# A decoder kernel: order of the powers and constant copies, place of the cell's scaled copies, and fills and a table load in front of the wide block

**Profile.** One profiled execution on the slowest core, in us unless ns is written; L12 is line 12 of the kernel. 1 busy time (PEld: TensorE's weight loads), 2 busy tenths in 40 slices (PEclk: granted clock), 3 DMA queues, 4 the chain that ended last, 5 costly groups with the idle time before them and its releaser, 6 DMA issues. The chain is left out here.

```text
span 488.1 us, 10731 instructions
## 1 busy us (share of the span) xinstructions
PE 416.2 (85%) x4186; PEld 287.2 (59%) x4186; DVE 345.9 (71%) x752; ACT 287.9 (59%) x502; POOL 185.6 (38%) x150
## 2 busy tenths in 40 slices
PE   2999789988947677989997879789969999999991
PEld 1466325565634554777776546535648788888880
DVE  3487598667977973557446579798877977777764
ACT  1787586638837654776765468417745566666630
POOL 5652285444313602273411363244312034444411
PEclk9999999999987787999999999999996999999996
DMA  3641000000000001200000000000003222221101
GB/s 110 186 122 25 0 0 3 0 2 1 3 2 0 0 1 31 48 3 19 23 8 3 2 2 1 1 1 1 3 1 99 89 93 91 93 92 43 44 1 43
DMA packets 23372, 15.73 MB, mean 32 GB/s; under 512 B 9541, under 2 KB 22042, under 8 KB 23322
## 3 DMA queue, kind: packets, MB, share of 16 engines
q1 hardware_dynamic: 22488, 14.69, 10.1%
q10 hardware_dynamic: 834, 0.37, 0.3%
HBM read 14.49 MB, written 0.56 MB: 31 GB/s over the span
## 5 line engine op out<-in xcount | busy, mean ns | idle before, releaser
L364 POOL TENSOR_TENSOR Kx<-KT,head_of 128x1024 f32<-128x1024 f32 x32 | 60.8, 1910 | 48.7 <-PE psum L744 32.4
L630 DVE TENSOR_REDUCE mx<-psum 128x16 f32<-128x1024 f32 x32 | 39.1, 1222 | 21.9 <-PE psum L744 21.5
L1971 DVE TENSOR_TENSOR psum<-psum,sg 128x512 f32<-128x512 f32 x48 | 33.4, 700 | 22.2 <-PE psum L1386 14.3
L1931 ACT ACTIVATE sg<-psum 128x512 f32<-128x512 f32 x48 | 28.6, 596 | 23.7 <-PE psum L1386 23.7
L554 ACT ACTIVATE Pr<-Pr 128x1024 f32<-128x1024 f32 x32 | 33.8, 1057 | 9.5 <-DVE Pr L639 7.7
L1384 PE MATMUL psum<-XH,WH 128*128 128x512 f32 x96 | 39.0, 407 | 0.4 <-DVE PL L1975 0.4
L1386 PE MATMUL psum<-XH,WL 128*128 128x512 f32 x96 | 38.6, 402 | 0.0
L1385 PE MATMUL psum<-XL,WH 128*128 128x512 f32 x96 | 38.6, 402 | 0.0
L766 PE MATMUL psum<-identf,Pr 128*128 128x128 f32 x256 | 34.5, 277 | 4.7 <-ACT Pr L554 4.4
L568 ACT ACTIVATE PT<-psum 128x512 f32<-128x512 f32 x64 | 34.7, 594 | 5.3 <-PE psum L766 3.9
L744 PE MATMUL psum<-Kx,QT 64*64 64x512 f32 x256 | 34.4, 613 | 0.7 <-ACT QT L346 0.7
(11 more groups left out here) (325 smaller groups left out, 1057.7 us busy)
## 6 DMA issues: line engine op xcount, KB each, us to landing
weight<-routing_rows SPq DMA_DIRECT2D x8, 512.0 KB, 4.6
We<-in_L_ffn_wg_dram SPq DMA_DIRECT2D x8, 192.0 KB, 2.4
We<-in_L_ffn_wu_dram SPq DMA_DIRECT2D x8, 192.0 KB, 2.5
We<-in_L_ffn_wd_dram SPq DMA_DIRECT2D x8, 192.0 KB, 3.9
QKr<-in_L_attn_w_qkv_dram SPq DMA_DIRECT2D x32, 32.0 KB, 1.8
ffw<-in_L_attn_ff_w_dram SPq DMA_DIRECT2D x2, 256.0 KB, 3.2
C<-in_ctx_dram SPq DMA_DIRECT2D x1, 512.0 KB, 4.5
bw<-in_L_ffn_w_dram SPq DMA_DIRECT2D x2, 256.0 KB, 3.8
```

The lines of the kernel that those rows point to most:

```text
L364: return pool.tensor_tensor(ch["Kx"][:, t % 2, :, :], ch["KT"][:, tile_cols(t)].unsqueeze(1).to_broadcast([P, 8, P]), ch["head_of"][:, :]. ...
L630: dve.tensor_reduce(mx[:, s, :], scores_of(s), AX, ALU.max).then_inc(max_done, 1)
L1971: dve.tensor_tensor(psum[:, HC + c, :], psum[:, HC + c, :], sg[:, c, :], ALU.mult).then_inc(prod_done, 1)
```

**Timings so far.**

| what | value |
|---|---|
| median of three runs | 491.69 us |
| profiled execution, its own time | 489.92 us |
| its span in the profile | 488.1 us |
| TensorE busy | 416.2 us (85%) |
| VectorE busy | 345.9 us (71%) |
| ScalarE busy | 287.9 us (59%) |
| GpSimd busy | 185.6 us (38%) |
| first two variances of the first norm done on VectorE | 5.98 and 7.23 us |
| scaled tiles done behind the second power | 12.09 us |
| last VectorE work of the norm ahead of the wide block | ends at 188.50 us |
| TensorE's granted clock, 184 to 186 us | 1.00 of 2.4 GHz |
| the same, 186 to 188 us | 0.54 |
| the same, 188 to 192 us | 0.50 |
| the same, 192 to 194 us, 194 to 196 us | 0.76, 1.00 |

**Reference program.**

```python
# layer 0, attention: starts with a norm, then a recurrent cell of 8 steps, dt = 0.1
xn = ln(x, g_attn, b_attn)
q, k, v = split(xn @ qkv_w + qkv_b)           # 16 heads of 8, causal softmax
attn = heads(q, k, v) @ out_w + out_b
x = x + attn
xs = ln(x, g1, b1); vs = 0
for _ in range(8):
    u = tanh(attn @ w_ctx + xs @ w_x + b_inl)
    vs = vs + 0.1 * (u - xs - vs)
    xs = xs + 0.1 * vs
# ... gelu MLP, local attention, quantised FFN, each with a norm behind it
x = ln(x + ffn(x))                             # in front of layer 1
# layer 1, wide attention: 16 heads of 64
proj = einsum('bpv,havn->bhapn', x, w_qkv)     # softmax(q k / 8) v, then w_o
# ... cross attention, mixture of experts
```

**Patch.** In the first norm GpSimd now computes the powers before it copies the two constants (`copies`), TensorE starts with three float32 products of the cleared value tile and no longer runs the six bf16 fills behind the first statistics, and it waits for the constants behind the transposes. In the cell `lag` is written by VectorE, the first `pull` is dropped (step 1 reads `lag` in its place), and ScalarE starts with tanh. The norm ahead of the wide block gets five more bf16 products behind its transposes, and ScalarE's dummy Exp, which loads the table, moves from the wide block's start to the start of that norm.

```diff
--- before.py
+++ after.py
@@ -201,11 +201,6 @@
                 pool.memset(ch["Vx"][64 * odd:64 * odd + 64, :, :, 16 + odd:17 + odd], 1.0).then_inc(small_done, 1)
             pool.wait_ge(small_done, 7)
 
-            pool.wait_ge(loaded, all_loaded)
-            pool.tensor_copy(ch["identb"][:, :], ch["identf"][:, :]).then_inc(small_done, 1)
-            pool.tensor_copy(ch["causal"][:, :], ch["causalf"][:, :]).then_inc(small_done, 1)
-            pool.wait_ge(small_done, 9)
-
         @block.scalar
         def _(act):
             act.dma_start(ch["X"][:, TH:NT, :], x_rows[:, TH:NT, :]).then_inc(x_in1, 16)
@@ -222,16 +217,29 @@
 
         @block.tensor
         def _(pe):
+            pe.wait_ge(small_done, 7)
+            ones = ch["Vx"][:, :, :, :].rearrange("p b h e -> p (b h e)")
+            for _n in range(3):
+                pe.matmul(psum[:, 4, :], ones[:, 0:P], ones[:, 0:512], start=True, stop=True)
             pe.wait_ge(loaded, all_loaded)
             pe.transpose(psum[:, 5, 0:NPAR], prow[0:NPAR, :], ch["identf"][0:NPAR, 0:NPAR]).then_inc(turned, 1)
-            pe.wait_ge(small_done, 9)
-            pe.wait_ge(kept, 1)
-    return later, ((x_in0, 16), (x_in1, 16))
+
+    def copies(pool):
+        pool.wait_ge(loaded, all_loaded)
+        pool.tensor_copy(ch["identb"][:, :], ch["identf"][:, :]).then_inc(small_done, 1)
+        pool.tensor_copy(ch["causal"][:, :], ch["causalf"][:, :]).then_inc(small_done, 1)
+        pool.wait_ge(small_done, 9)
+
+    def copies_ready(pe):
+        pe.wait_ge(small_done, 9)
+        pe.wait_ge(kept, 1)
+    return later, ((x_in0, 16), (x_in1, 16)), (copies, copies_ready)
 
 
 
 def norm(nc, ch, src, dst, featT=None, gain=None, shift=None, eps=1e-5, out=None, after=None, spare=None, low=None,
-         sums=None, ahead=False, turn_halves=(0, 1), project=None):
+         sums=None, ahead=False, turn_halves=(0, 1), project=None, behind=None, fill=0, table=None):
+
 
 
 
@@ -250,6 +258,7 @@
         (low_kept,) = stage_semaphores(nc, ch, "low_kept") if low is not None else (None,)
         (summed,) = stage_semaphores(nc, ch, "summed") if sums is not None else (None,)
         proj_done, proj_kept = stage_semaphores(nc, ch, "proj_done", "proj_kept") if project is not None else (None, None)
+        (table_set,) = stage_semaphores(nc, ch, "table_set") if table is not None else (None,)
         block = st.enter_context(stage_block(nc, ch))
 
         def cols(half):
@@ -314,6 +323,8 @@
                 part = slice(half * TH, (half + 1) * TH)
                 pool.wait_ge(var_done, half + 1)
                 pool.tensor_tensor(rstd[:, part], var[:, part], ch["minus_half"][:, part], ALU.pow).then_inc(root_done, 1)
+            if behind is not None:
+                behind[0](pool)
 
         if featT is not None:
             @block.tensor
@@ -329,12 +340,19 @@
                         pe.wait_ge(normed, t + 1)
                         mm = pe.transpose(psum[:, 6 + half, i * P:(i + 1) * P], dst[:, t, :], ch["identf"][:, :])
                     mm.then_inc(turned, 1)
+                for _n in range(fill):
+                    pe.matmul(psum[:, spare, :], ch["identb"][:, :],
+                              ch["causal"][:, :].unsqueeze(1).to_broadcast([P, 8, S]), start=True, stop=True)
+                if behind is not None:
+                    behind[1](pe)
                 if project is not None:
                     pe.wait_ge(feat_kept, 1)
                     pe.matmul(psum[:, 6, :], project[0], featT[:, cols(0)], start=True, stop=True).then_inc(proj_done, 1)
 
             @block.scalar
             def _(act):
+                if table is not None:
+                    act.activation(ch["pad"][:, 0, 0:1], ch["unround"][:, :], table).then_inc(table_set, 1)
                 for half in turn_halves:
                     act.wait_ge(turned, half + 1)
                     scale = par[:, gain:gain + 1] if gain is not None else 1.0
@@ -930,9 +948,8 @@
         @block.scalar
         def _(act):
             def pulled(h, i):
-                if i:
-                    act.wait_ge(state_done[h], i)
-                    act.wait_ge(lag_done[h], i)
+                act.wait_ge(state_done[h], i)
+                act.wait_ge(lag_done[h], i)
                 act.activation(pull[:, h, :], half_of(xs, h), ACT.Copy, scale=-dt * dt).then_inc(pull_done[h], 1)
 
             def squash(h, i):
@@ -942,9 +959,6 @@
                 act.activation(u[:, h, :], psum[:, h, :], ACT.Tanh, bias=ch["params"][:, 6:7])\
                     .then_inc(tanh_done[h], 1)
 
-            for h in range(2):
-                act.activation(lag[:, h, :], half_of(xs, h), ACT.Copy, scale=-dt * dt).then_inc(lag_set[h], 1)
-                pulled(h, 0)
             for i in range(steps):
                 for h in range(2):
                     squash(h, i)
@@ -964,7 +978,7 @@
                     pool.wait_ge(move_done[h], i)
                     if i == 1:
                         pool.wait_ge(pre_done[h], 1)
-                    pool.wait_ge(pull_done[h], i)
+                    pool.wait_ge(*((lag_set[h], 1) if i == 1 else (pull_done[h], i - 1)))
                     pool.tensor_tensor(half_of(xs, h), half_of(xs, h), move[:, h, i % 2, :], ALU.add)\
                         .then_inc(state_done[h], 1)
             for h in range(2):
@@ -977,21 +991,20 @@
                 if i >= 3:
                     dve.wait_ge(state_done[h], i - 2)
                     dve.wait_ge(pre_done[h], i - 1)
-                if i == 1:
-                    dve.wait_ge(lag_set[h], 1)
-                else:
-                    dve.wait_ge(lag_done[h], i - 1)
+                dve.wait_ge(*((lag_set[h], 1) if i == 1 else (lag_done[h], i - 1)))
                 dve.scalar_tensor_tensor(out=move[:, h, i % 2, :], in0=u[:, h, :], scalar=dt * dt, in1=lag[:, h, :],
                                          op0=ALU.mult, op1=ALU.add).then_inc(move_done[h], 1)
 
             def lagged(h, i):
                 dve.wait_ge(move_done[h], i)
-                dve.wait_ge(pull_done[h], i)
-                dve.wait_ge(lag_set[h], 1)
+                dve.wait_ge(*((lag_set[h], 1) if i == 1 else (pull_done[h], i - 1)))
                 dve.scalar_tensor_tensor(out=lag[:, h, :], in0=move[:, h, i % 2, :], scalar=1.0 - dt - dt * dt,
-                                         in1=pull[:, h, :], op0=ALU.mult, op1=ALU.add)\
+                                         in1=lag[:, h, :] if i == 1 else pull[:, h, :], op0=ALU.mult, op1=ALU.add)\
                     .then_inc(lag_done[h], 1)
 
+            for h in range(2):
+                half_ready(dve, x_ready, h)
+                dve.tensor_scalar(lag[:, h, :], half_of(xs, h), -dt * dt, None, ALU.mult).then_inc(lag_set[h], 1)
             for i in range(1, steps + 1):
                 for h in range(2):
                     moved(h, i)
@@ -1431,8 +1444,8 @@
         QK = ((ch["QT"][:, :], ch["KT"][:, :]), (spare[:, 0, :], spare[:, 1, :]))
         qk_in = stage_semaphores(nc, ch, "qk_in0", "qk_in1")
         out_in = stage_semaphores(nc, ch, "out_in0", "out_in1")
-        (v_in, exp_ready, qk_high, qk_low, out_high, out_low, v_high, v_low) = stage_semaphores(
-            nc, ch, "v_in", "exp_ready", "qk_high", "qk_low", "out_high", "out_low", "v_high", "v_low")
+        (v_in, qk_high, qk_low, out_high, out_low, v_high, v_low) = stage_semaphores(
+            nc, ch, "v_in", "qk_high", "qk_low", "out_high", "out_low", "v_high", "v_low")
         (qk_done, qk_kept, v_done, v_kept, scores_done, max_done, centred, exp_done, sum_done, inverse_done,
          probs_done, turned, turned_kept, pv_done, ctx_high, ctx_low, out_done, out_kept, second_kept, rows_turned, added) = \
             stage_semaphores(
@@ -1681,7 +1694,6 @@
                     act.activation(CH[:, s, :].rearrange("p (t b q) -> p b t q", b=2, q=S)[:, b],
                                    psum[:, 2 + b, :].rearrange("p (t q) -> p t q", q=S), ACT.Copy).then_inc(ctx_high, 1)
 
-            act.activation(ch["pad"][:, 0, 0:1], ch["unround"][:, :], ACT.Exp).then_inc(exp_ready, 1)
             keep_qk(0, 0)
             keep_qk(0, 1)
             for t in range(4):
@@ -2128,8 +2140,8 @@
             ch.sb("Wo" + parts, [2, D], dt, wide)
         w = ch["wqkv0"]
         with joined_stages(nc, ch):
-            later_loads, x_in = load_inputs(nc, ch, ins, cst)
-            _, feat = norm(nc, ch, X, R, XT, gain=0, shift=1, after=x_in, spare=5)
+            later_loads, x_in, behind = load_inputs(nc, ch, ins, cst)
+            _, feat = norm(nc, ch, X, R, XT, gain=0, shift=1, after=x_in, behind=behind)
             q, k = small_qkv(nc, ch, (w[:, 0:D], XT), (w[:, D:2 * D], XT), bias=True, after=feat)
 
             _, x_ready = attend(nc, ch, q, k, values=(w[:, 2 * D:3 * D], XT), causal=True, v_bias=V_BIAS, loads=later_loads,
@@ -2146,7 +2158,7 @@
```

(2 more changed lines are left out.)

**After the run.** The kernel now needs 1.1% less time.

The changed kernel takes 484.25 us (median of 12 runs, 482.94 to 488.51), the kernel before 490.07 us beside it (12 runs, 487.55 to 493.54). The ratio is 0.9894, with a 95% interval of 0.9865 to 0.9923: about 5.2 us less (0.0106 of 490), and the medians are 5.8 us apart. The profiled execution took 483.26 us with a span of 481.4 us, against 489.92 and 488.1.

What follows compares the result with a forecast made beforehand. It took the bound to be TensorE waiting for short chains on other engines, or leaving such waits at a low clock, at three ramps: 2.0 + 2.8 + 0.5 = 5.3 us, from 491.7 to 486.4 us, range 484.0 to 490.0.

Steps and rivals of the forecast that it cites:

- Elsewhere nothing changes, so a ramp's saving passes to the end.: Whole kernel: outside the three stage starts nothing changes, so the local savings, 5.3 us in sum, reach the end.
- First ramp: First norm at the kernel's start: powers before constant copies let XT start near 10.4 instead of 12.40, 2.0 us saved.
- float32 products as the limit: First norm: three float32 products, six passes from about 5.1 us, become the limit and end near 9.6.
- the clock rises 3.9 us after TensorE starts: First norm: TensorE's clock rises after 3.9 us of work, until when float32 passes take 0.86 us each.
- Second ramp: Recurrent cell: tanh no longer behind four ScalarE copies saves 1.8 us, steadier steps 1.0 more, sum 2.8 us.
- the steps give back 1.0 more: Recurrent cell: steps 1.97 and 1.71 us apart return to the steady 1.32, saving 1.0 us.
- Third ramp: Wide block's start: five fills cost about 0.7 us but raise the clock sooner, 0.5 us net saved; table load hides.
- hold the block for 0.7 us: Before the wide block: five fills at 0.43 us end near 189.3, past the last DVE work at 188.50, costing about 0.7.
- The repayment: Wide block's first products: the clock rises sooner than at 192.9, worth up to 1.8 us on nine passes.

**Why the prediction was right, and where its steps missed.**

The prediction said 486.4 us in a range of 484.0 to 490.0; measured were 484.25 us, and 484.55 in a second set of runs. Of the 2.15 us between forecast and result 1.6 are its starting point: it counted from 491.69 us (three runs), and the kernel before took 490.07 beside the changed one.

**The main cause** is what it named: less waiting at the starts of three stages (its three "ramps": the first norm, the recurrent cell, the wide block), and after it less work at TensorE's lower clock. In one trace of each kernel (the profiled pair) the first norm's output starts 1.8 us earlier, the cell is 2.4 us shorter, and the wide block's first VectorE reduction follows the norm in front of it 1.5 us sooner. Undone one at a time, each part brought its own delay back, and the kernel took 487.5 us without the cell's part, 487.6 without the first and 487.2 without the fills in front of the wide block, against 484.3 to 484.6 (and 485.0 for the kernel that differs only in the place of the table load, in the same set of runs as these three). By their intervals alone (0.3% to either side, 1.5 us) these totals are barely told apart; the traces carry the argument.

**"Elsewhere nothing changes, so a ramp's saving passes to the end."** This step failed. The instructions elsewhere are the same, but not their clock, and the savings did not pass through as they were. The traces of the eight kernels show it (times in us):

| kernel of the trace | cell's last update ends | from there to the start of the norm's last VectorE instruction ahead of the wide block | TensorE's granted clock there | from the wide block's first reduction to the end |
|---|---|---|---|---|
| before the change | 80.35 | 107.46 | 0.89 | 291.7 |
| changed, cell's copies back on ScalarE | 78.22 | 107.46 | 0.90 | 292.9 |
| changed, first ramp as before | 78.18 | 107.44 | 0.90 | 292.8 |
| changed, table load back | 77.17 | 105.48 | 0.91 | 293.2 |
| changed, without the five fills | 76.98 | 105.39 | 0.91 | 292.2 |
| changed, without float32 products | 76.53 | 105.20 | 0.93 | 292.8 |
| changed, second trace | 76.47 | 105.21 | 0.92 | 292.8 |
| changed | 76.12 | 105.03 | 0.94 | 293.2 |

The stages between the cell and the wide block took 107.4 to 107.5 us in the three traces that came to them at 78.2 us or later, and 105.0 to 105.5 in the five that came at 77.2 or before. So some 2.2 us of the gain lie where the kernels hardly differ, and undoing the cell's part or the first ramp loses them with the local delay: that accounts for those two kernels' lying 3 us above the changed one where their local delays are 1.2 to 1.8. The stages behind the wide block's first reduction gave 0.5 to 1.5 us back. These are single traces, and no kernel here shifts the start of those stages and nothing else, so that the time of arrival decides the 2.2 us is read from the table and not proved.

Runs at equal clocks point the same way. At a mean granted clock of 0.956, five runs of the kernel before have a median of 487.8 us and seven of the changed kernel 484.1, which is 3.7 us; at 0.949, nine and three runs, they have 488.8 and 486.0, which is 2.8. The typical local savings make 1.2 + 1.4 + 1.0 = 3.6. The rest of the 5 us goes with a higher clock: the medians are 0.955 and 0.956 in the two sets of the changed kernel, 0.946 and 0.949 in those of the one before.

**First ramp (the kernel's start, with the powers ahead of the constant copies), forecast 2.0 us.** The order was right: powers first, float32 products as the limit. The size hung on the assumption that the clock rises 3.9 us after TensorE starts. TensorE came to the instruction behind the products at 9.72 us in one trace and at 10.05 to 10.57 in four others, so the norm's output started at 10.6 to 11.6, with 11.3 as the median, against 12.4 to 12.5: 1.8 us in the best trace, about 1.2 as a rule. The step that assumed a fixed moment for the rise was mis-sized. The products were also not needed: without them the kernel took 483.6 us against 484.6 beside it, and the first VectorE reduction of the attention came 0.07 us later.

**Second ramp (the cell, with its scaled copies off ScalarE), forecast 1.8 us for the wait and 1.0 for the clock.** The wait is 1.71 us. The failed step is "the steps give back 1.0 more" as a fixed part: with the copies put back on ScalarE TensorE was idle for the same 2.34 us and the clock did not fall, and the cell lost only 1.36 us. The 1.04 us is there only when the fall comes: it came in one of two traces with the old cell and in none of six with the new one. And the forecast missed a new cost of 0.36 us: in step 1 VectorE reads `lag` from SBUF in place of `pull` from PSUM, and of the two updates of `lag` the second takes 1.04 us instead of 0.69 while GpSimd's adds run beside it, two of which take 1.78 and 1.72 us instead of 1.27. 1.71 less 0.36 is the 1.36 that was measured, up to rounding.

**Third ramp (the wide block, with five bf16 fills in front of it), forecast 0.5 us net.** For its size this is the term that was most off: 1.5 us in the profiled pair, 1.0 in the second trace. The forecast had the fills start at the low clock and hold the block for 0.7 us (its own times, 189.3 and 188.50, make 0.8). In the second trace they did, for 0.54 us; in the profiled one the clock was high and they held nothing. The repayment was too small in the forecast, which allowed up to 1.8 us and took 1.2: it is 1.5 us (8.57 - 7.61 + 0.54), since the clock was up before the first product was through. The fills carry this ramp: without them the first reduction came 8.84 us behind the norm, with them 7.05 to 7.93. The table load's move is worth 0.2 to 0.3 us, in the trace alone.

That the sum of 5.3 us was so near the measured 5.2 to 5.8 is in part luck. The first and second terms were 0.8 and 1.4 us too large as a rule, the third 0.5 too small, which leaves 3.6; some 2.2 us came from stages that the forecast had at nothing, and others gave part of it back.

**What to carry to other kernels.**

Ahead of a stage that starts behind a block's border, a few products that need nothing are worth their time even at the low clock: they cost 0.54 us here and saved 1.5. Ahead of a chain that is waiting for loads they were worth nothing, so first put the chain in order. When an operand moves from PSUM to SBUF, look at what GpSimd does at that time. Never book a clock fall as a fixed cost from one trace: compare several, or runs at an equal granted clock. And time the stages that a change does not touch as well: here they moved by 2.2 us.

**What the runs showed of the hardware.**

TensorE's clock did not follow the idle time alone. After 2.34 us without a product in the cell it fell to 1.2 GHz in one execution (0.59 from 60 to 64 us) and stayed at 2.4 GHz in another with the same instructions around it. In front of the wide block it fell while the engine was transposing, 1.33 us busy of 2 us in the second trace of the changed kernel, with no idle time over 1.1 us from 171 us on. The windows view of that trace:

```profile
178.00:180.00 2.00, 1.33 (x5) 0.69 (x5) 1.83 (x9) 0.36 (x1) 1.08 (x2) 1.00 0.00 0
180.00:182.00 2.00, 2.00 (x7) 0.99 (x7) 1.49 (x4) 0.84 (x2) 0.00 (x0) 0.53 0.00 0
182.00:184.00 2.00, 1.70 (x5) 0.69 (x4) 0.37 (x1) 0.00 (x0) 0.00 (x0) 0.61 0.00 0
184.00:186.00 2.00, 2.00 (x9) 1.24 (x8) 0.00 (x0) 1.20 (x2) 0.00 (x0) 1.00 0.28 61
```

The Trainium skill, page "TensorE: Matmul & The Clock Gate", section "What's actually happening", says that a hardware monitor sets the clock to one of two levels by how busy the engine has been recently. The traces agree on the two levels: every stretch is at 0.50 or 1.00, or a mean of both.

GpSimd and VectorE slowed each other in the cell's first step. The per-line view of GpSimd's adds (duration in ns: shortest, median, longest), first of the kernel before and then of the changed one:

```profile
L968 POOL TENSOR_TENSOR XT<-XT,move x14: 1263/1273/1277, 59.6 to 77.8; 128x512 f32<-128x512 f32 x14
```

```profile
L982 POOL TENSOR_TENSOR XT<-XT,move x14: 1264/1272/1778, 56.0 to 73.6; 128x512 f32<-128x512 f32 x14
```

In the trace of the changed kernel the instruction that started first kept its time, and the other one lost. The first update of `lag` (from 56.00 us) took 0.69 us and the add behind it (from 56.04) 1.78; the second update (from 57.32) started inside that add and took 1.04; the next add (from 57.78), inside that update, took 1.72. All six traces with the new cell have the 1.04 us update; the two with the old cell do not. The Trainium skill, page "SBUF — State Buffer", section "Who interferes with whom", says that a VectorE instruction with two SBUF inputs contends with a GpSimd instruction that reads SBUF. The traces agree: it is the update that reads both inputs from SBUF (0.69 and 1.04 us), and no longer once one input is in PSUM (0.69 us in the later steps). No kernel here changed that operand alone.
